# Graph convolutions in one kernel: ScalarE builds three lane tiles of every second group instead of two

**Trace summary.** How to read it: one execution, slowest core, us unless ns; L and a number is a source line. 1 busy time by engine, 2 the same in 40 slices (tenths; PEclk the granted TensorE clock), 3 DMA queues, 4 the chain that set the end, 5 groups by cost and what they waited for, 6 DMA issues and landing times.

```text
span 7949.7 us, 314500 instructions
## 1 busy us (share of the span) xinstructions
PE 5389.5 (68%) x120763; PEld 4841.2 (61%) x120763; DVE 6962.7 (88%) x9588; ACT 5180.9 (65%) x12507; POOL 3400.0 (43%) x2217
## 2 busy tenths in 40 slices
PE   4420006989789889999999996665566666566665
PEld 4410006888767777777777776555465666565665
DVE  9899944444479999999999998998998999999999
ACT  6730021222268888888888887888566888567886
POOL 5610045778523333333333333555000888002886
PEclk8655557999878887787777776555566555666555
DMA  4000006999833333333333332333598333696333
GB/s 51 17 16 0 14 7 234 334 336 334 290 107 103 104 105 102 105 104 103 106 102 104 105 103 88 85 85 83 171 295 279 94 94 93 225 293 223 93 94 78
DMA packets 510505, 1064.67 MB, mean 134 GB/s; under 512 B 125620, under 2 KB 316404, under 8 KB 493268
## 3 DMA queue, kind: packets, MB, share of 16 engines
q1 hardware_dynamic: 376660, 781.87, 28.9%
q0 software_dynamic: 113856, 281.66, 13.9%
q10 hardware_dynamic: 19904, 0.13, 0.2%
HBM read 777.90 MB, written 285.50 MB: 134 GB/s over the span
## 4 chain that ended last, share of the span: by engine, by line
DVE 33%; issue 22%; PE 19%; ACT 8%; DVEq 7%; DMA 6%; POOL 3%; ACTq 3%; SPq 0%; POOLq 0%
PE ps L1110 11%; DMA dw_in<-dst_wide 4%; PE ps L1005 4%; DVE wide_hotb L1800 3%; PE ps L1144 3%; DVEq L1741 3%; DVE keys L1337 3%; DVE keys L1338 3%; ACT apartb L857 3%; DVEq L1603 3%; DVE acc L1608 2%; POOL found L582 2%; DVE whole L1692 2%; DVE mirr L1696 2%; DVE low L1699 2%
## 5 line engine op out<-in xcount | busy, mean ns | idle before, releaser
L582 POOL DMA_INDIRECT xs_buf<-xd_rows,src_idx x488 | 877.3, 1798 | 1819.3 <-DVE mirr L1696 1672.9
L582 POOL DMA_INDIRECT got<-val_rows,dst_idx x586 | 1046.0, 1785 | 1261.4 <-DMA val_rows<-val_out 1077.8
L1800 DVE TENSOR_SCALAR wide_hotb<-sw_inb,slot_id 128x2048 bf16<-128x2048 bf16 x976 | 922.7, 1014 | 54.6 <-PE ps L1144 54.4
L1084 PEld LDWEIGHTS ps<-w2c,hid 128*128 128x128 f32 x7808 | 950.9, 198 | 13.7
L1035 PEld LDWEIGHTS ps<-wide_tab,wide_hot 128*128 128x128 bf16 x23424 | 632.3, 102 | 519.8 <-DVE wide_hot L1593 493.3
L1084 PE MATMUL ps<-w2c,hid 128*128 128x32 f32 x7808 | 927.5, 279 | 0.0
L1599 DVE TENSOR_TENSOR lane_hotb<-rel_all,iota_b 128x3584 bf16<-128x3584 bf16 x441 | 890.2, 2019 | 11.4 <-ACT rel_all L870 7.5
L1005 PE MATMUL ps<-row_tab,dst_hot 128*128 128x32 bf16 x31488 | 816.6, 178 | 115.6 <-DVE dst_hot L1552 99.2
L1110 PE MATMUL ps<-got,lane_hotb 128*128 128x48 bf16 x14112 | 636.6, 214 | 376.9 <-DVE acc L1608 190.9
L1599 DVE TENSOR_TENSOR wide_hotb<-rel_all,iota_b 128x3584 bf16<-128x3584 bf16 x438 | 884.3, 2019 | 0.2 <-ACT rel_all L870 0.2
L1005 PEld LDWEIGHTS ps<-row_tab,dst_hot 128*128 128x128 bf16 x31488 | 805.0, 97 | 127.6 <-issue 79.3
(11 more groups left out here) (385 smaller groups left out, 11686.4 us busy)
## 6 DMA issues: line engine op xcount, KB each, us to landing
dw_in<-dst_wide SPq DMA_DIRECT2D x128, 1312.0 KB
xd_rows<-xd_out SPq DMA_DIRECT2D x128, 984.0 KB
sw_in<-src_wide SPq DMA_DIRECT2D x244, 512.0 KB, 4.5
sw_inb<-src_wide SPq DMA_DIRECT2D x244, 512.0 KB, 5.3
val_rows<-val_out SPq DMA_DIRECT2D x488, 192.0 KB, 4.2
sw_inb<-src_byte SPq DMA_DIRECT2D x244, 256.0 KB, 4.5
msg_rows<-msg_out SPq DMA_DIRECT2D x244, 200.0 KB, 2.2
got<-val_rows,dst_idx POOLq DMA_INDIRECT x586, 3.9
```

What stands on the lines that cost most here:

```text
L582: return pool.indirect_dma_start(out=into, out_offset=None, in_=table, in_offset=bass.IndirectOffsetOnAxis(index, 0))
L1084: last = mm(ps_v[:, h * CH + t, :], hid[:, t % 4, at:at + P], w2c[:, :], start=False, stop=h == 1 and t == CH - 1)
L1800: last = v.tensor_scalar(wide_hot2[q % 2][:, half, :], sw_in2[q][:, :], slot_id[:, half:half + 1], None, ALU.is_equal)
```

**Old kernel.**

- time, median of 3: 7946.4 us
- profiled execution, time: 7951.53 us
- its span: 7949.7 us
- VectorE (DVE) busy: 6962.7 us (88%)
- TensorE matmul (PE) busy: 5389.5 us (68%)
- ScalarE (ACT) busy: 5180.9 us (65%)
- GpSimd (POOL) busy: 3400.0 us (43%)
- second convolution's collection: about 7291 to 7910 us of the span

**Computes.**

```python
def gcn_conv(h, W, b):
    hw = h @ W
    msg = hw[row] * norm[:, None]
    agg = jax.ops.segment_sum(msg, col, num_segments=N)
    return agg + b
h = jnp.tanh(gcn_conv(x, W1, b1))
h = jnp.tanh(gcn_conv(h, W2, b2))
```

**Change tried.** Two numbers of far tiles per layer take the place of one, chosen by the parity of the group. In the collections of both convolutions, groups with odd q get three far tiles from ScalarE and thirteen from VectorE; the groups with even q, and the first layer's collection, stay at two and fourteen. ScalarE's small buffers grow by one tile.

```diff
-    FAR_TILES, FAR_TILES2 = 4, (2, 2, 2)
-    NEAR, NEAR2 = 2 * CH - FAR_TILES, [2 * CH - n for n in FAR_TILES2]
+    FAR_TILES, FAR_TILES2 = 4, ((2, 2), (2, 3), (2, 3))
+    NEAR, NEAR2 = 2 * CH - FAR_TILES, [[2 * CH - n for n in of] for of in FAR_TILES2]
...
-        rel_neg2 = sb("rel_negb", [P, max(FAR_TILES2)], of=pf)
-        apart2 = sb("apartb", [P, max(FAR_TILES2), 2 * P], BF16, of=pf)
+        rel_neg2 = sb("rel_negb", [P, max(FAR_TILES2[1])], of=pf)
+        apart2 = sb("apartb", [P, max(FAR_TILES2[1]), 2 * P], BF16, of=pf)
...
             def far_hots2(l, i, q):
-                far, near = FAR_TILES2[l], NEAR2[l]
+                far, near = FAR_TILES2[l][q % 2], NEAR2[l][q % 2]
...
             def collect(l):
-                near = NEAR2[l]
-
...
                 def turn(i, q, warm=True):
+                    near = NEAR2[l][q % 2]
```

**Estimate beforehand.** VectorE bounds the convolutions' collections at 2.10 us a group; the bound passes to ScalarE, whose mean group is also 2.10 us, saving 0 to 8 us in all. Forecast 7942 us, range 7920 to 7964 us.

**After the run.** Change in run time: +0.44%.

The changed kernel takes 7981.68 us (median of 8 runs, 7971.62 to 7989.94), the kernel before 7946.12 us (8 runs): a ratio of 1.0044, 95% interval 1.0033 to 1.0055. It is slower by 36 us, outside the predicted range. The profiled execution has a span of 7982.3 us.

A forecast was written before the change was run, and what follows sets the result against it.

The forecast's parts named there:

- That VectorE set the period, and that half a tile less would take 0.07 us off it: Convolutions' collections: VectorE sets 2.10 us a group; its mean turn falls by at most 0.07 us, alone 42 us over 586 groups.
- That GpSimd's gathers only follow VectorE: Convolutions' collections: GpSimd's 1.80 us spans look tight but end some 0.82 us after comparisons; three early calls took only 0.95 us.
- That the bound passes to ScalarE: Convolutions' collections: the bound passes from VectorE to ScalarE at almost the same period, 0.00 to 0.01 us less a group.
- ScalarE's own group in the loop: Convolutions' collections: ScalarE's short group takes 1.785 us, its longer 2.41 with 0.41 and 0.21 added, the mean 2.10 us.
- The way to be slower: ScalarE's steady loop costs some 0.03 us a group more than its start shows: period 2.13 us, 7964 us; slower 0.17.
- That the mean of a group counts, not its longer kind: Convolutions' collections: four buffers smooth the alternation, so ScalarE's mean of 2.10 us counts and not the longer group's 2.41 us.

**Why the prediction was wrong.**

The main cause: in its steady loop ScalarE needs 2.17 us for the mean of a two-tile and a three-tile group (8.69 us for four), not 2.10, so it became slower than VectorE's old turn of 2.10 us. The difference of 0.07 us over 586 groups is about 40 us; 36 were measured. The two collections grew by 16.7 and 16.8 us in the traces, since the first 30 groups or so of each still run at VectorE's new turn. The 0.07 us are no datapath work: with ScalarE's loop written out, so that waits and addresses hold constants, and three tiles still built in every second group, the kernel took 7945.25 us beside 7953.21 of the kernel before (ratio 0.999, 0.998 to 1.000). That is what the prediction's sum gives without the missing term, 0 to 8 us less than before.

**That VectorE set the period, and that half a tile less would take 0.07 us off it: right.** With VectorE's tile dropped and ScalarE untouched the kernel took 7914.18 us beside 7953.21, 39 us by the medians and 37 by the ratio of 0.9953; the prediction had at most 42 us for this alone. A comparison of thirteen tiles took 1878 ns in that run, where one of fourteen took 2011.

**That GpSimd's gathers only follow VectorE: right.** In that same run their mean span fell from 1792 to 1725 ns, 67 ns, as much as VectorE's turn, though nothing of them was changed. In the changed kernel their starts wait for TensorE and their lengths go from 1.08 to 1.81 us, and still, in the stretch from 7519 to 7532 us, each ends 0.81 to 0.83 us behind the end of a comparison (start us, length us):

```profile
7519.72 1.88 DVE L1599 TENSOR_TENSOR wide_hotb<-rel_all,iota_b 128x3328 bf16<-128x3328 bf16 x1
...
7521.35 1.08 POOL L582 DMA_INDIRECT got<-val_rows,dst_idx  x1 [0.89 <-PE ps L1110]
...
7522.19 2.02 DVE L1599 TENSOR_TENSOR lane_hotb<-rel_all,iota_b 128x3584 bf16<-128x3584 bf16 x1
...
7523.21 1.81 POOL L582 DMA_INDIRECT got<-val_rows,dst_idx  x1 [0.79 <-PE ps L1110]
```

The comparisons end at 7521.60 and 7524.21, the gathers at 7522.43 and 7525.02. In the Trainium skill, SBUF — State Buffer, section "SBUF: two separate sides", a gather started from GpSimd has its descriptors written by GpSimd, which is locked out of a port pair that it shares with VectorE while VectorE runs an operation in a 2-port mode. The same section says that a VectorE operation with two SBUF inputs, as this comparison has, takes the pair only against a GpSimd operation that reads SBUF. The trace has the pattern of a lock, but the rule as stated does not say whether it holds for a gather beside this comparison, and no run here shows the lock itself; why the gathers end with the comparisons stays open.

**That the bound passes to ScalarE: right.** In the changed kernel TensorE's waits end with ScalarE's Relu (132 us of 135 in 400 us of the trace), and with ScalarE's load alone, VectorE left at fourteen tiles, the time was 7989.02 us beside 7953.21, ratio 1.0044, the same as with the whole change. Effects don't add here: the slower of two engines is the time.

**ScalarE's own group in the loop: this term was mis-sized, and here the prediction failed.** The prediction took 1.785 us for the short group from the start of the collection, where ScalarE doesn't wait, and added 0.41 and 0.21 us for the third tile. Those additions were right: 2.40 us were measured for the longer group outside the loop, 2.41 predicted. But the start lies outside the loop and its waits hold constants. Inside, a wait for count `i * 4 + (q - 3)` has register arithmetic ahead of it, 35 ns long with some 0.04 us around it, and in the trace it runs only once the wait before, for the distances, is over. So the Relu starts 0.11 us behind the distances instead of 0.03, in three groups of four, and the first distance once in four starts 0.08 us later too: 0.31 us in four groups, which is the excess (8.69 - 8.38). Before the change the arithmetic ahead of the Relu ran inside the 0.32 us that ScalarE waited for TensorE anyway; with the loop written out in the kernel before, the time stayed at 7953.42 beside 7953.21 us. The 0.32 us between VectorE's turn and ScalarE's 1.785 us were read as free time, and a quarter of them (0.31 / 4 = 0.08 us) was not: 0.24 us were free, and the third tile needs 0.31 a group on the mean. The 0.07 us that are missing are the loss. The Trainium skill, Perfetto Trace Analysis, section "Sequencer-only Instruction (DRAIN, etc)", says that the sequencer waits for the semaphores of an instruction that it executes itself, and reads the next only when that one is done; the order of the records in this trace agrees, with the distances' end at 7524.88, the arithmetic at 7524.90 and the Relu at 7524.98.

The price could have been read before the change. In the first layer's collection the same function runs in a loop as well, and there ScalarE doesn't wait for TensorE. The rows of the kernel before, 4885 to 5590 us:

```profile
L862 ACT ACTIVATE lane_hotb<-apartb,ones 128x512 bf16<-128x512 bf16 x144 | 104.0, 722 | 15.8
L862 ACT ACTIVATE wide_hotb<-apartb,ones 128x512 bf16<-128x512 bf16 x143 | 103.2, 722 | 10.2
```

That is 26.0 us of idle time without a releaser over 287 groups, 0.09 us each, where the start of the collection, outside the loop, has 0.03 us: 0.06 us a group, three of the four gaps of 0.08 us in four groups.

**The way to be slower was named, and sized at less than half.** The prediction named branches and register work in the loop as the strongest way to be slower, gave them 0.03 us a group from no row, and 7964 us; the loop costs 0.08 us (0.31 over four groups). The range ended at that guess. As ScalarE's forecast period was equal to VectorE's old turn of 2.10 us, each further 0.01 us of ScalarE cost 6 us and none could be won, so the forecast of a gain of 4 us had its risk on one side alone, which the chances (0.23 faster, 0.17 slower) didn't show.

**That the mean of a group counts, not its longer kind: right.** With three tiles in every fourth group only, loop as it was, the kernel took 7940.52 us beside 7958.77, ratio 0.9977 (0.9966 to 0.9988), near the 20 us less that VectorE's quarter tile gives.

What stays open is how the 0.08 us split among the arithmetic of waits, that of addresses and the branches, by experiment; the split above is read from the gaps in one trace.

**What to carry to other kernels.**

Work that is moved to an engine with idle time must fit into what is left once all that hides in that idle time is paid; take the engine's own period from a loop in which the same instructions run without waiting for another engine, and not from the groups written out ahead of the loop. When two engines come out level, the expected gain is none, and every small omission on the side of the receiver counts in full: move less, so that a margin is left (one tile in four groups gave 0.23% where one in two lost 0.44%). In this kernel a wait on a computed count behind another wait cost ScalarE 0.08 us once ScalarE was the bound; with constants nothing was lost.

**What the hardware showed that was not expected.**

A register operation of 35 ns between two waits on ScalarE's queue moved the next instruction by 0.08 us; four groups of the collection took 8.69 us in the loop with such operations and 8.38 with the loop written out. It is printed as idle time of ScalarE, with another engine as its releaser as long as a real wait covers it, and without one when it is all that is left (5 us over 46 groups, 0.11 us each, of which 0.03 are there without it too).

GpSimd's gathers end with VectorE's comparisons: in the kernel before, and in the changed one where ScalarE sets the pace, 0.81 to 0.83 us behind the end of a comparison, while three calls at the start of the collection took 0.94 to 0.95 us each. GpSimd, 85% busy in the collection before the change (341 of 400 us), was a follower and no bound.
